# The repeated output bias moves from one load to another

### What is the reference?

```python
x = x + 0.5 * ffn(layernorm(x))      # 8 experts, top 2, weights w1, w2, biases b1, b2
x = x + attention(layernorm(x))      # RWKV: ..., einsum(wkv * r, Wo) + bo
x = x + 0.5 * ffn(layernorm(x))      # the same feed-forward weights again
```

### Which lines change?

The packed tile loses its last 128 columns, and the attention's weight tile gets a fifth block of 128 columns that holds them. The packed load shrinks from 157 to 29 numbers per partition, and the attention load grows from 512 to 640. GpSimd's first addition of the bias waits for the attention load in place of the packed one. The engines' steps and the order of the loads stay.

```diff
-        att_T = sb("att_T", [P, 4, P])
-        pack = sb("pack", [P, len(COLS) + 3 * E + P])
+        att_T = sb("att_T", [P, 5, P])
+        pack = sb("pack", [P, len(COLS) + 3 * E])
...
-        bo_all = pack[:, len(COLS) + 3 * E:]
+        bo_all = att_T[:, 4]
...
                 if u == 0:
-                    pool.wait_ge(pack_in, 16)
+                    pool.wait_ge(att_in, 16)
...
-        np.repeat(np.asarray(L0_ffn_gate_b)[None, ::-1], P, axis=0), np.repeat(np.asarray(L0_attn_bo)[None], P, axis=0)], axis=1)
-    att_w = np.stack([np.asarray(w).T for w in (L0_attn_Wk, L0_attn_Wv, L0_attn_Wr, L0_attn_Wo)], axis=1)
+        np.repeat(np.asarray(L0_ffn_gate_b)[None, ::-1], P, axis=0)], axis=1)
+    att_w = np.stack([np.asarray(w).T for w in (L0_attn_Wk, L0_attn_Wv, L0_attn_Wr, L0_attn_Wo)]
+                     + [np.repeat(np.asarray(L0_attn_bo)[None], P, axis=0)], axis=1)
```

### What does the profiler show before the change?

One profiled execution on the slowest core, in us unless ns is written; L12 is line 12 of the kernel. 1 busy time (PEld: TensorE's weight loads), 2 busy tenths in 40 slices (PEclk: granted clock), 3 DMA queues, 4 the chain that ended last, 5 costly groups with the idle time before them and its releaser, 6 DMA issues.

```text
span 80.5 us, 1982 instructions; the slowest of 8 cores (79.3 to 80.5 us)
## 1 busy us (share of the span) xinstructions
PE 74.8 (93%) x584; PEld 71.5 (89%) x584; DVE 67.1 (83%) x264; ACT 59.3 (74%) x177; POOL 48.9 (61%) x107
## 2 busy tenths in 40 slices
PE   1997999999999999999998999999999999999930
PEld 1996799999999999899897997989999999999920
DVE  0354899998799998999999999999998856659890
ACT  6113779639999997599899698699899999770500
POOL 6540427208880789739898364229699899975400
PEclk9999999999999999999999999999999999999999
DMA  1958810000000000000000000000000000100032
GB/s 18 230 107 272 292 57 0 12 0 0 0 0 4 0 0 12 0 0 0 0 0 12 0 0 0 0 0 0 0 8 0 0 0 4 65 0 0 12 130 65
DMA packets 2235, 2.62 MB, mean 33 GB/s; under 512 B 256, under 2 KB 1840, under 8 KB 2224
## 3 DMA queue, kind: packets, MB, share of 16 engines
q1 hardware_dynamic: 1728, 2.16, 8.6%
q10 hardware_dynamic: 496, 0.33, 2.5%
HBM read 1.96 MB, written 0.52 MB: 31 GB/s over the span
## 4 chain that ended last, share of the span: by engine, by line
PE 88%; ACT 3%; DVE 3%; issue 1%; POOL 1%; DVEq 0%; POOLq 0%
PE O L1006 36%; PE Z L977 11%; PE Z L981 9%; PE Z L978 9%; PE O L915 5%; PE TR L938 4%; PE TR L1037 2%; PE AT L1023 2%; PE SM L953 2%; PE AT L1025 2%; DVE OUT L803 2%; PE AT L1030 2%; PE SM L952 2%; ACT S L591 1%; PE SM L961 1%
## 5 line engine op out<-in xcount | busy, mean ns | idle before, releaser
L1006 PE MATMUL O<-w_f,H 128*128 128x128 f32 x252 | 33.0, 277 | 0.2 <-ACT H L628 0.2
L1006 PEld LDWEIGHTS O<-w_f,H 128*128 128x128 f32 x252 | 30.6, 191 | 0.8 <-issue 0.7
L628 ACT ACTIVATE H<-Z,pack 128x256 f32<-128x256 f32 x64 | 26.0, 489 | 2.4 <-PE Z L981 2.4
L977 PE MATMUL Z<-y_hi,w_hi 128*128 128x256 f32 x64 | 20.4, 318 | 0.1
L981 PE MATMUL Z<-y_lo,w_hi 128*128 128x256 f32 x64 | 18.3, 286 | 0.0
L978 PE MATMUL Z<-y_hi,w_lo 128*128 128x256 f32 x64 | 18.0, 281 | 0.0
L591 ACT ACTIVATE S<-O,comb 128x128 f32<-128x128 f32 x56 | 15.7, 395 | 0.6 <-PE O L1006 0.4
L526 POOL TENSOR_TENSOR fold<-S 128x256 f32<-128x256 f32 x19 | 13.9, 733 | 3.5 <-ACT S L591 2.0
L977 PEld LDWEIGHTS Z<-y_hi,w_hi 128*128 128x128 f32 x64 | 12.2, 190 | 0.7 <-issue 0.7
L981 PEld LDWEIGHTS Z<-y_lo,w_hi 128*128 128x128 f32 x64 | 12.0, 188 | 0.3
L978 PEld LDWEIGHTS Z<-y_hi,w_lo 128*128 128x128 f32 x64 | 12.2, 190 | 0.0
(11 more groups left out here) (104 smaller groups left out, 140.4 us busy)
## 6 DMA issues: line engine op xcount, KB each, us to landing
w_f<-w SPq DMA_DIRECT2D x1, 512.0 KB, 7.4
X<-x SPq DMA_DIRECT2D x3, 128.0 KB, 7.2
out<-OUT SPq DMA_DIRECT2D x3, 128.0 KB, 1.8
w_f<-w SPq DMA_DIRECT2D x2, 128.0 KB, 4.4
w_f<-w SPq DMA_DIRECT2D x1, 256.0 KB, 6.6
att_T<-att_w SPq DMA_DIRECT2D x1, 256.0 KB, 6.9
X<-x ACTq DMA_DIRECT2D x1, 128.0 KB, 4.7
pack<-packed ACTq DMA_DIRECT2D x1, 78.5 KB, 2.6
```

The costliest lines, as they stand in the source:

```text
L628: last = nc.scalar.activation(h_slot(j)[:, n], z_bank(j)[:, n], ACT.Relu, bias=b1_col[:, e:e + 1])
L977: nc.tensor.matmul(z, w1_hi[:, e], y_hi[f][:, n], start=True, stop=False)
L1006: last = nc.tensor.matmul(out_bank(j, b // TILES)[:, b * P:(b + 1) * P], h_slot(j)[:, b * P:(b + 1) * P], w2_f[:, e], start=True, stop=True)
```

### How fast was the old version?

| | |
|---|---|
| median of 3 runs | 82.65 us (82.47 to 82.9) |
| the profiled execution's own time | 82.39 us |
| its span, slowest core (cores: 79.3 to 80.5) | 80.5 us |
| TensorE matmul busy | 74.8 us, 93% |
| VectorE / ScalarE / GpSimd busy | 67.1 / 59.3 / 48.9 us |
| chain that ended last | TensorE 88%, ScalarE 3%, VectorE 3% |
| mean granted TensorE clock, all cores | 0.995 to 1.000 |

### What happened to the run time?

The edit hardly moved the run time (-0.36%).

The kernel after takes 82.17 us (median of 13 runs, 81.94 to 82.42), against 82.47 us (82.18 to 82.9) for the kernel before beside it: a ratio of 0.9964, 95% interval 0.9946 to 0.9982, or 0.30 us less. All medians, ratios and mean spans here leave out executions in which one die ran at a lower clock, or which took over 1.5% more than the fastest of the same kernel. The profiled execution of after took 82.42 us and its slowest core 80.6 us, no less than the 80.5 us of the profiled execution before. So one execution of each doesn't show the gain, and the two slowest cores can't simply be laid side by side.

The account below looks back on a forecast made before the run. The first 10 us were taken as bound by loads, with TensorE busy almost without a gap after about 12 us. 82.65 us less 0.1 to 0.3, the last load costing nothing, gave 82.45 us, range 81.95 to 82.95.

Parts of the forecast that it names:

- Transfer time as the size: Packed load, beside unit 0 of x and first w1 part: 64 KB at 232 GB/s is 0.28 us, the most they gain.
- Unit 0 of x gains 0.1 to 0.2 us: First loads: unit 0 of x, issued ahead of the packed load, gains only a part, by estimate 0.1 to 0.2 us.
- A start that comes earlier shifts everything behind it: After about 12 us TensorE is busy almost without a gap, so an earlier start shifts all behind it; nothing else shrinks.
- The longer last load costs nothing: Last load: 0.28 us more, landing at about 11.6 us, before its first reader, VectorE at 13.08 us; no cost.
- Smaller rows may not save in proportion: Packed load: rows of 116 bytes may not save time in proportion, pulling the gain toward nothing.
- The way to a slower time: Unit 1 of x and b2 start earlier, taking bandwidth from unit 0 or w1: some 0.4 us later, 83.1 us.

### Why was the prediction right, and where it was not?

**The main cause.** The 64 KB of repeated bias shared the DMA engines with the weights of the first layer while these were being waited for, and now they come behind them. With a packed load of 14.5 KB the third part of w1 was rounded at 7.84 us on the mean core, with 78.5 KB at 8.08, with 206.5 KB at 8.37. These are means of four, two and one profiles, and single profiles lay between 7.71 and 8.00 with 14.5 KB, and at 8.01 and 8.15 with 78.5. Everything behind follows at a fixed distance: on each core the span is the start of the first down projection plus 69.5 us. With the 64 KB put back as unused columns on the packed load, and the bias left in its new place, the ratio to the kernel before was 0.9996. With the bias not loaded at all it was 0.9967, with the bias as the last load of ScalarE's queue 0.9974, and for the change itself 0.9964 and, in a second comparison, 0.997. Each of these intervals is at least as wide as the gain, so what carries the case is that three kernels without the bytes, one of them measured twice, agree, and that landings and spans move with the dose: with 206.5 KB, 128 KB more than before, the mean core's span was 80.27 us, against 80.04 before and 79.91 with the bias not loaded.

**Transfer time as the size.** It was said that 64 KB at 232 GB/s are 0.28 us, the most that can be gained. The first part of w1 moved by 4.28 - 3.95 = 0.33 us and the third by 8.08 - 7.84 = 0.24 us, so the term was sized well; the 0.33 us lie above the forecast's limit by less than single profiles with the same load differ (3.86 to 4.09). The first part's gain can't count, as that part is needed much later. On core 1 before, VectorE was done with its half of the first part at 6.16 us, and TensorE's first job started at 7.83. The second part didn't move (rounded at 6.72 us with 78.5 KB and 6.73 with 14.5 on the mean core), as ScalarE rounds it behind other work on most cores, so what counts is mainly the third's 0.24 us. The Trainium skill, "DMA: Bandwidth & Descriptors", section "Issuing engines are not separate DMA queues", says that DMAs of all issuing engines run on the same 16 engines and interleave. The trace agrees: 64 KB less on a load of ScalarE's queue moved a landing on SyncE's by 0.33 us.

**Unit 0 of x gains 0.1 to 0.2 us: wrong.** It was said to gain a part, as its load is under way beside the packed one. Its statistics started at 3.17, 3.13 and 3.17 us with 14.5, 78.5 and 206.5 KB in the packed load. It is issued at 0.74 us, the packed load at 1.11 and the first w1 part at 1.17 us; the bytes cost what was issued after them. A spare load of 192 KB issued at 1.55 us left the first w1 part at 4.13 us (4.09 without it) and pushed the third to 8.80, which fits. The Trainium skill's "DMA: Bandwidth & Descriptors", section "Queues, rings and completion order", says that each DMA engine takes turns between the queues that have work for it; no run here shows the turns themselves.

**A start that comes earlier shifts everything behind it: right, but not every core's start came earlier.** The first down projection waits for the later of two chains: weights landed and split, or unit 0 of x normed, turned over and multiplied (about 2.59 us from TensorE's first job). Only the first got shorter. In the first pair of profiles core 2 was held by weights and went from 80.4 to 79.9 us; core 7 was held by x and stayed at 79.8 us, though its third part of w1 was rounded 0.60 us sooner. The time is that of the slowest core, and in five of the eight profiles that core waited for weights. This fits that the slowest cores' mean span fell by 0.28 us and that of all cores by 0.21 us in the second comparison, and, with the bias not loaded or in a load of its own at the end, by 0.18 or 0.19 against 0.08 to 0.13 us; but the differences between the two means lie within the scatter. The prediction gave one sum for a core and didn't look at how the cores differ. The measured gain of 0.30 us lies at the upper end of its 0.1 to 0.3 us. Its likeliest time of 82.45 us was 0.28 us too high: 0.10 us of that is the gain, taken as 0.20, and 0.18 us is its starting point, 82.65 us from three runs, where the kernel before took 82.47 us beside the change.

**The longer last load costs nothing: right.** It is issued at about 4 us and lands in 7.5 us (6.9 before), at 11.5 us; its first reader came at 13.08 us without a wait, as before. Leaving the bias out of all loads brought nothing more (ratio 0.9967), to within some 0.2 us.

**Smaller rows may not save in proportion: not seen.** The packed rows went from 628 to 116 bytes, and the packets under 512 bytes from 256 to 384 in the profile. The Trainium skill's "DMA: Bandwidth & Descriptors", section "Specifications", asks for at least 512 bytes for full rate; the first part of w1 still gained the whole 0.33 us, so the bytes that left counted more than the shape of those that stayed. No run kept the bytes and changed the rows alone.

**The way to a slower time did not come about.** It was unit 1 of x and b2 starting sooner and taking bandwidth from w1. The third part of w1 came 0.24 us earlier on the mean core, and unit 0 of x no later.

What stays open: how the 0.3 us adds up over the cores. The profiles show the first down projection only 0.06 us earlier on the mean core, because TensorE's first job was later in them (7.71 against 7.59 us) for a reason that isn't shown, and single executions scatter by more than the gain.

### What carries over to other kernels?

Where a kernel is full behind its first real work, look for the load whose landing releases that work, on the slowest core and not on the one that the page happens to show, and move every byte that is first read later behind it, whichever queue it goes by. Issue order decides who pays: bytes didn't delay what was issued before them. When a program ends with its slowest core, shortening a scattered wait can be worth more than the mean core shows, but only until another chain of that core ends last. One profile of each kernel can't show a gain of this size: here the third part of w1 was rounded between 7.22 and 8.80 us on the eight cores of one execution.

### What did the runs show of the hardware that was not expected?

A late landing can cost more than its delay. With 192 KB more behind the packed load, TensorE of two cores waited 0.99 and 0.81 us ahead of the third part of w1, and its granted clock then fell from 1.00 to 0.50, from 2.4 to 1.2 GHz. These cores started their first down projection at 12.90 and 12.76 us, the six others at 11.32 to 11.88 us. One of the six had waited 0.99 us too and kept its clock.

GpSimd's addition of the bias (line 551, 128x256) got slower by itself. The view of the tile X1B, before:

```profile
L551 POOL TENSOR_TENSOR X1B<-X,pack x4: 634/638/640, 18.2 to 45.5; 128x256 f32<-128x256 f32 x4
```

and after (minimum, median, maximum in ns):

```profile
L551 POOL TENSOR_TENSOR X1B<-X,att_T x4: 731/733/742, 18.2 to 45.5; 128x256 f32<-128x256 f32 x4
```

It took 733 to 736 ns on the slowest core of all seven profiles in which the bias doesn't lie in the packed tile, a tile of its own and the bytes put back included, and 637 to 640 ns on the eight cores before. Only the place of the repeated operand differs; why that counts 0.1 us wasn't tried. It costs no time here: GpSimd sat idle 6.9 us in all ahead of the four additions in both kernels, waiting for VectorE, and VectorE reads the first sum at 35.6 us, long after the addition at 18.2.
